# GpSimd waits at every gather of a graph aggregation for VectorE's weighing sixteen steps back

## What was changed

Each gather of step 16 and later, in both aggregations, also waits until VectorE has weighed the step sixteen places before it (the semaphore `ready` counts weighings). The wait on the ring stays.

```diff
+FETCHED_AHEAD = 16
...
                     if g >= RING and j % RUN == 0:
 
                         pool.wait_ge(s["summed"], base["summed"] + (g - RING) * PER + j // RUN + 1)
+                    if step >= FETCHED_AHEAD:
+
+                        pool.wait_ge(s["ready"], base["ready"] + step - FETCHED_AHEAD + 1)
                     nc.gpsimd.indirect_dma_start(
                         out=rows[:, g % RING, j, :], out_offset=None, in_=table[:, :],
                         in_offset=bass.IndirectOffsetOnAxis(ap=node_of[:, step:step + 1], axis=0)).then_inc(gathered[g % RING], 16)
```

## The computation

```python
def _gat_layer(x, src, dst, W, b, a, g, beta, N, concat):
    h = x @ W.T + b
    ...
    score = s_src[src] + s_dst[dst]
    e = jnp.exp(-jax.nn.leaky_relu(score, ALPHA))
    h_prime = jax.ops.segment_sum(e[:, None] * h[dst], src, num_segments=N)
    ... # layer norm
    return jax.nn.elu(h_prime) if concat else h_prime
heads = [_gat_layer(embeds, ..., concat=True) for i in range(H)]      # 8 heads of 64
out = _gat_layer(jnp.concatenate(heads, axis=1), ..., concat=False)   # 1 head of 256
...
# _moe: for each of 8 experts
    h = jax.nn.gelu(tokens @ w1[e] + b1[e], approximate=False)
    out = out + combine[:, e:e + 1] * (h @ w2[e] + b2[e])
```

## Where the time went without the edit

| what | before |
|---|---|
| median of 3 runs (lowest to highest) | 6003.56 us (6001.48 to 6005.77) |
| profiled execution, its time / its span | 6008.62 us / 6006.9 us |
| PE, DVE, ACT, POOL busy share of the span | 82%, 71%, 40%, 55% |
| 1900 to 2300 us ("heads"): PE, DVE, POOL busy of 400 us | 340.17, 334.38, 302.78 |
| 4300 to 5000 us ("out"): PE, DVE, POOL busy of 700 us | 618.74, 394.44, 531.01 |
| gathers in these two windows | 320, 555 |
| DMA share and granted clock of TensorE in them | 0.82 and 0.99; 0.52 and 0.91 |
| one gather of "heads", from issue to landing, 2800 to 2900 us: least, median, most | 3.7, 3.8, 5.0 us |

### Profiler output for the unedited kernel

The page is one execution under the profiler, slowest core; times in us unless marked ns, Lnnn a source line. Parts: engine busy times, 40 slices in busy tenths (PEclk is TensorE's granted clock), DMA queues, the critical chain, the costliest instruction groups (busy, mean ns, idle before and its releaser), DMA issues. The chain is left out here.

```text
span 6006.9 us, 96747 instructions
## 1 busy us (share of the span) xinstructions
PE 4933.6 (82%) x21312; PEld 2742.7 (46%) x21312; DVE 4273.7 (71%) x15762; ACT 2405.0 (40%) x6496; POOL 3286.0 (55%) x3459
## 2 busy tenths in 40 slices
PE   5577888888688888888888886689889898898887
PEld 3222222223333333333333332466666666676665
DVE  3588999997788888888887885455555555555553
ACT  1102777774233333333333342233343334433333
POOL 0000000000677777777777774777777777777772
PEclk8788999999899999999999998798999989889998
DMA  2100000000788888888888887555555555555554
GB/s 82 64 1 1 0 0 0 0 0 0 207 242 243 242 244 241 245 241 245 241 243 240 242 242 152 149 137 139 139 137 139 139 138 138 139 139 139 137 134 46
DMA packets 325651, 847.60 MB, mean 141 GB/s; under 512 B 73909, under 2 KB 97661, under 8 KB 325256
## 3 DMA queue, kind: packets, MB, share of 16 engines
q0 software_dynamic: 224256, 690.38, 42.0%
q1 hardware_dynamic: 101000, 152.57, 8.5%
HBM read 816.28 MB, written 26.36 MB: 140 GB/s over the span
## 5 line engine op out<-in xcount | busy, mean ns | idle before, releaser
L988 POOL DMA_INDIRECT out_rows<-table,shared_node_of x1712 | 1641.0, 959 | 575.8 <-issue 484.3
L988 POOL DMA_INDIRECT heads_rows<-table,shared_node_of x1712 | 1623.9, 949 | 564.7 <-issue 476.9
L1174 PE MATMUL heads_banks<-heads_rows,heads_hot 128*128 128x512 f32 x3424 | 1726.9, 629 | 193.0 <-DVE heads_rows L1045 191.7
L1174 PE MATMUL out_banks<-out_rows,out_hot 128*128 128x256 f32 x3424 | 1212.3, 443 | 210.4 <-DVE out_hot L1049 207.7
L1045 DVE TENSOR_TENSOR heads_rows<-heads_rows,heads_ps_k 128x512 f32<-128x512 f32 x1712 | 1157.2, 676 | 1.0
L1121 ACT ACTIVATE sums<-heads_banks x856 | 513.5, 600 | 1340.6 <-PE heads_banks L1174 1340.4
L1174 PEld LDWEIGHTS heads_banks<-heads_rows,heads_hot 128*128 128x128 f32 x3424 | 584.3, 193 | 698.5 <-issue 477.7
L1121 ACT ACTIVATE late_sums<-out_banks x856 | 324.7, 384 | 1360.4 <-PE out_banks L1174 1356.4
L1174 PEld LDWEIGHTS out_banks<-out_rows,out_hot 128*128 128x128 f32 x3424 | 624.0, 208 | 424.6 <-DVE out_hot L1049 195.1
L496 POOL IOTA sort_member<- 1x856 f32 x1 | 4.8, 4766 | 1233.6 <-PE sort_ps_b L883 1233.6
L853 PE MATMUL sort_ps_a<-sort_by_tile,sort_by_lane 125*128 125x367 f16 x1650 | 542.4, 331 | 148.1 <-ACT sort_by_lane L766 83.6
(11 more groups left out here) (345 smaller groups left out, 6327.6 us busy)
## 6 DMA issues: line engine op xcount, KB each, us to landing
heads_lanes<-lane_rows SPq DMA_DIRECT2D x214, 256.0 KB
out_lanes<-lane_rows SPq DMA_DIRECT2D x214, 256.0 KB
heads_rows<-table,shared_node_of POOLq DMA_INDIRECT x1712, 4.0
out_rows<-table,shared_node_of POOLq DMA_INDIRECT x1712
table<-proj_rows SPq DMA_DIRECT2D x50, 253.9 KB
table<-mid_rows SPq DMA_DIRECT2D x50, 127.0 KB
proj_x_raw<-in_x POOLq DMA_DIRECT2D x5, 1250.0 KB, 15.6
moe_x_raw<-in_x SPq DMA_DIRECT2D x50, 125.0 KB
```

Of the source, the lines that this page charges most:

```text
L988: nc.gpsimd.indirect_dma_start(out=rows[:, g % RING, j, :], out_offset=None, in_=table[:, :], in_offset=bass.IndirectOffsetOnAxis(ap=node_ ...
L1174: ins = nc.tensor.matmul(banks[:, bass.ds(info[r], width)], hot[:, g % HOTS, j, :], rows[:, g % RING, j, 0:width], start=False, stop=True, ...
```

## Measured

The kernel now needs 2.6% more time.

The changed kernel took 6159.9 us (median, 6154.58 to 6178.8), the kernel before beside it 6004.9 us (6001.48 to 6011.74): a ratio of 1.0264, 95% interval 1.0253 to 1.0275, so 155 us slower. The profiled execution has a span of 6166.4 us against 6006.9 us.

What follows compares the result with a forecast made beforehand. The prediction took GpSimd's stream of gathers, 1.25 us a step and 4280 us in all, as the bound. One longer delay in each of 50 blocks added 40 + 20 = 60 us, giving 6065 us, range 5995 to 6180.

Steps and rivals of the forecast that it cites:

- the side: Whole kernel: slower by over 0.2%, chance 0.63; within 0.2% had 0.27, faster by over 0.2% had 0.10.
- the size: Both aggregations: a loss of 40 + 20 = 60 us in all, ending at 6065 us.
- The stream of gathers is the bound, and what holds it is added to the end: GpSimd, both aggregations: 1.25 us a step, 4280 us; longer holds add to the end unless they replace a ring wait.
- A wait that is already satisfied costs nothing: GpSimd's gathers: a satisfied wait is free, as the gap is 0.30 us with and without the ring's wait.
- About 3 us of a delay of VectorE are absorbed: VectorE against GpSimd: 2.5 us of block work left 0.5 us, so about 3 us of delay are absorbed.
- One longer delay in each of the 50 blocks, costing 0.8 us in "heads" and 0.4 us in "out", 60 us in all: Both stages: one longer delay a block, 40 us in "heads" and 20 us in "out".
- one block in which VectorE started from the least lead: The shown stretch: scores had just waited for a landing; 2.5 us of block work held up VectorE, 0.5 us were left.
- Where TensorE is the laggard the old wait on the ring bites at the same place, which keeps the loss small: Ring wait: VectorE is tied within two or three groups of TensorE, so the old wait bites at much the same place.
- 100.3 us of waits on the ring: GpSimd before the change: the ring blocked it for 58.7 + 41.6 us, read as blocking the new wait might partly take over.

## Review

### Why the prediction was right on the side and wrong on the size

Main cause: GpSimd gathers without a pause at one step per 1.25 us and has no spare speed, while VectorE is often late by several steps, because block work (the work on finished blocks of 125 nodes) stands between its weighings. The ring of 24 steps let GpSimd gather through these delays; held to 16 steps it loses time that it can't make good. With the new wait in place, but the block work moved behind the steps, the streams of gathers lasted 2163.4 and 2167.8 us; with the block work between them 2280.8 and 2237.7 us; in the kernel before 2158.5 and 2166.1 us. Outside the last two blocks of each stage GpSimd was held for 115 and 58 us with the block work in between, and for 2 and 0 us without it. And one pause of VectorE is a large part of it: letting VectorE combine the ELU of a block three steps later took the time from 6159.9 to 6094.69 us with the new wait (the kernel before took 6004.9 and 5997.15 us beside the two, so the loss fell from 2.64% to 1.64%), and changed nothing without it (5998.86 against 5997.15 us).

Point by point:

- The stream of gathers is the bound, and what holds it is added to the end: right. The two streams grew by 122.3 and 71.6 us, and the span by 159.5 us. Some 34 us came back behind the last gather of each stage, which the prediction did not have.
- A wait that is already satisfied costs nothing: right within the spread of the runs. With all waits in place but looking 24 steps back, where they can hold nothing, the ratio was 0.9999 (0.9989 to 1.0009).
- About 3 us of a delay of VectorE are absorbed: right for a delay that begins when VectorE has just waited for a landing. With the wait looking only 12 places back, the loop from gather to score to weighing to the next held gather took 7.23 us in the stretch read; looking 16 places back, it has the 10.0 us of eight gathers, so 2.8 us to spare.
- One longer delay in each of the 50 blocks, costing 0.8 us in "heads" and 0.4 us in "out", 60 us in all: this is the step that failed. The time that GpSimd was held grew by 120 and 74 us, that is 2.4 us a block in "heads" and 1.5 us in "out". About 24 us of it (8 and 16) lie in the last two blocks of each stage, where gathers land late (in "heads" up to 10.7 us after issue, against 3.8 us at the median); these holds stayed when the block work was taken out from between the steps, and the prediction had no term for them. The size was a guess, taken from one block in which VectorE started from the least lead. That is not the usual state: in the kernel before 887 of 1696 gathers of "heads" from the seventeenth on start with 16 or more steps unweighed, so a lead that the new wait forbids was in use half of the time. Counting one more block, or the place of VectorE against GpSimd in several windows, would have shown it. The count says that the limit will bind and not for how long: in "out" only 231 gathers started so, and GpSimd was held for 74 us more there, against 120 us in "heads".
- Where TensorE is the laggard the old wait on the ring bites at the same place, which keeps the loss small: wrong. It rested on reading 100.3 us of waits on the ring as blocking; 268 such waits hold 82 us of the usual gap of 0.305 us, and about 19 us are left. The ring hardly ever held anything, so the new wait replaced nothing.
- Not foreseen: where both waits stand ahead of a gather and the new one is written behind the ring's, a held gather starts 0.78 us after its release and not 0.27 us. With the new wait written first the kernel took 6137.6 us, ratio 1.0223 against 1.0264, about 25 us of the 155.

What stays open: how the hold in "out" divides between the pauses of VectorE there. No run moved one of them. That block work causes the 58 us outside the last two blocks was shown; why gathers land late in the last two stays open.

Open too is TensorE's part. In one hold of "heads" whose timeline was read, VectorE's pause of 4.95 us had TensorE at the lower level of its clock (1.2 GHz, not 2.4) for 3.4 us. Outside the last two blocks, 44 of the 58 us of hold in "out" and 41 of the 115 us in "heads" fall in such stretches or within 2 us behind them, which with these 2 us cover 23% and 9% of the time. The lower clock alone is not the cause: without block work between the steps it covered half of "out" and GpSimd was not held there. How much of the hold it makes, on top of the block work, no run shows.

The Trainium skill, page "Perfetto Trace Analysis", section "What 'DMA-bound' means", names as one case the issuing engine whose track is solid with DMA slices, slices that are descriptor generation and not movement. The trace agrees that the slice is not the movement (0.95 us, while landing comes 3.8 us after issue at the median), but here the engine is the bound at a busy share of 76% (302.78 of 400 us, from 1900 us on, before the change): between the slices stand gaps of 0.30 us that no wait explains.

### What to carry to other kernels

A buffer that never fills is not a buffer that is too long: before its depth is cut, in slots or by a wait, count in the trace how far the producer stands ahead of each consumer at every issue, and look for time above the new limit, not only at the time spent blocked at the old one. If the producer is the bound, every delay of a consumer beyond the remaining lead is lost for good, and then either the lead has to stay or the consumer's own waits have to be moved to where they are short. Where two waits stand in front of one operation, look in the trace which of them rides with the operation and which has become an instruction of its own, and let the one that binds be the one that rides: here that was the one written first.

### What the runs showed of the hardware

- Of two waits ahead of a gather on GpSimd only one rides with the gather, in these kernels the one written first; the one written last is an instruction of its own, in the trace an EVENT_SEMAPHORE of 17 ns ahead of the gather. The kernel grew by 1688 instructions (96747 to 98435), which is the number of even places of both stages that have both waits (2 x 844), though 3392 waits were added. While they hold nothing they cost nothing that the runs can tell (ratio 0.9999 with the waits looking 24 places back); when the separate one holds, the gather starts 0.78 us after the release, and 0.27 us when the attached one does.
- The profile can put idle time to the wrong one of the two. It gives 66.2 us in 109 waits to TensorE's sums in "out" after the change; by the start times the sum that the ring asks for had ended at least 6.9 us before each gather. With the new wait written first the same row reads 33.8 us in 108 waits, the usual gap.
- The Trainium skill, page "DMA: Bandwidth & Descriptors", section "Anatomy of one DMA", has about 2.0 us of fixed cost and bytes / 436e9 s for a DMA of this path; for the 266,240 bytes of a gather of "heads" that is an estimate of 2.6 us. Here the median from issue to landing was 3.8 us with the DMA engines busy at 0.78 to 0.82 (and 2.8 us for half the bytes in "out", with the wait looking 12 places back), and the measurement decides: so the lead that hides a gather has to be taken from the trace.
- Where the kernel took a third longer (the wait looking 12 places back, one run) the mean granted clock of TensorE over the run was 0.851, against 0.926 with it looking 16 places back.
